# Graph attention on one core: loads a step earlier, another order within a step, additions a step later

## What was changed

SP loads the node numbers for batch `s` rather than `s - 1` in step `s`, and the query rows for batch `s - 1` rather than `s - 2`. On VectorE the additions to `acc` and `den` move from the end of the step of their batch into the next step, between the two first scans and `edge_max`; the query products come before the chain scans, and `mark_targets` follows the chain scans, ahead of the wait for `ps_outer`. On PE the transposed scores come ahead of the windows, and the two small products for `ps_alpha` move from the head of the step to behind them. ScalarE gets one more wait.

```diff
             def loads(s, i, m, on):
                 if on(0):
                     load_idx(mem, sp, src_tiles, s, m, score_ready, 1)
+                if on(0):
+                    wait(sp, onehotT_ready, s - 1)
+                    edges = bass.ds(8 * P * s, 8 * P)
+                    sp.dma_start(rel_wide[:, m % 2, :], mem.rel_flat[:, edges].to_broadcast([P, 8 * P])).then_inc(rel_loaded[m % 2], 16)
                 if on(1):
                     b, par = s - 1, (m - 1) % 2
-                    wait(sp, onehotT_ready, b - 1)
-                    edges = bass.ds(8 * P * b, 8 * P)
-                    sp.dma_start(rel_wide[:, par, :], mem.rel_flat[:, edges].to_broadcast([P, 8 * P])).then_inc(rel_loaded[par], 16)
-                if on(2):
-                    b, par = s - 2, m % 2
                     wait(sp, qe_ready, 2 * (b - 1))
                     sp.sem_inc(q_steps, 1)
...
                     dve.wait_ge(max_ready, c + 1)
+                if on(5):
+
+                    a = s - 5
+                    tight = load_flag(nc, mem.tight, mybir.EngineType.DVE, a)
+                    first = load_bases(nc, mem, mybir.EngineType.DVE, 8 * a, 1)[0]
+                    dve.wait_ge(alpha_ps, a + 1)
+                    dve.sem_inc(add_steps, 1)
...
+                    with dve.If(tight):
+                        dve.wait_ge(windows_ready, 8 * (a + 1))
+                        wait(dve, added, 8 * a)
+                        add(first, True).then_inc(added, 8)
+                    with dve.Else():
...
+                if on(3):
+
                     nc.vector.tensor_tensor(edge_max[:, :, :], tile_of[:, :, :],
                                             ps_max[:, ::P - 1].unsqueeze(2).to_broadcast([both, 2, 9]), ALU.mult).then_inc(edge_max_ready, 1)
                 if on(4):
...
-                if on(3):
-
-                    dve.wait_ge(edge_max_ps, c + 1)
...
                 if on(2):
 
                     b = s - 2
...
                 if on(3):
 
+                    dve.wait_ge(edge_max_ps, c + 1)
...
+                    wait(dve, windows_ready, 8 * (c - 1))
+                    mark_targets(nc, ps_iota, mem.rel, onehot[:, par, :, :], c).then_inc(onehot_ready, 1)
+                if on(3):
+
                     dve.wait_ge(outer_ps, c + 1)
...
-                    wait(dve, windows_ready, 8 * (c - 1))
-                    mark_targets(nc, ps_iota, mem.rel, onehot[:, par, :, :], c).then_inc(onehot_ready, 1)
                 if on(2):
 
-                    dve.wait_ge(prod_ready, 2 * (b + 1))
+                    dve.wait_ge(prod_ready, 2 * (s - 1))
                     nc.vector.tensor_reduce(score[:, m % 2, :], prod[:, :, :].rearrange("e g (k d) -> e (g k) d", d=DH),
                                             AX.X, ALU.add).then_inc(score_ready, 1)
-                if on(4):
-
-                    b = s - 4
-                    tight = load_flag(nc, mem.tight, mybir.EngineType.DVE, b)
...
-            pipeline(dve, BATCHES, 4, 4, batch)
+            pipeline(dve, BATCHES, 5, 4, batch)
...
-                if on(4):
-
-                    b, b_par = s - 4, m % 2
-                    pe.wait_ge(alpha_ready, b + 1)
-                    wait(pe, added, 8 * b)
-                    nc.tensor.matmul(ps_alpha[:, 0:1], mem.expand[:, :], alpha[0:HEADS, :], start=True, stop=True)
-                    nc.tensor.matmul(ps_alpha[:, 1:2], mem.ident[0:HEADS + 1, :], alpha[:, :], start=True, stop=True).then_inc(alpha_ps, 1)
...
                     nc.tensor.matmul(ps_diff, mem.ident[:, :], score[:, par, :], start=False, stop=True).then_inc(diff_ps, 1)
+                if on(2):
+
+                    pe.wait_ge(score_ready, s - 1)
+                    pe.sem_inc(product_steps, 1)
+                    nc.tensor.transpose(ps_score, score[:, m % 2, :], mem.ident[:, :]).then_inc(score_ps, 1)
+                if on(4):
+
+                    pe.wait_ge(alpha_ready, b + 1)
+                    wait(pe, added, 8 * b)
+                    nc.tensor.matmul(ps_alpha[:, 0:1], mem.expand[:, :], alpha[0:HEADS, :], start=True, stop=True)
+                    nc.tensor.matmul(ps_alpha[:, 1:2], mem.ident[0:HEADS + 1, :], alpha[:, :], start=True, stop=True).then_inc(alpha_ps, 1)
                 if on(4):
 
                     pe.wait_ge(total_copied, b + 1)
...
-                if on(2):
-
-                    pe.wait_ge(score_ready, s - 1)
-                    pe.sem_inc(product_steps, 1)
-                    nc.tensor.transpose(ps_score, score[:, m % 2, :], mem.ident[:, :]).then_inc(score_ps, 1)
...
                     act.wait_ge(ref_ready, c + 1)
+                    wait(act, alpha_ready, c)
                     nc.scalar.activation(gap[:, :], chain[:, 0, 8 * mc:8 * mc + 1], ACT.Relu,
```

More of the change, by code:

```diff
@@ L546, in batch, with add @@
                     dve.wait_ge(max_ready, c + 1)
+                if on(5):
[4 more added lines that the diff above has]
+                    dve.sem_inc(add_steps, 1)
+                    def add(base, scaled):
+                        for sums, rows, at in ((mem.acc, P, 0), (mem.den, HEADS + 1, 1)):
+                            window, extra = sums[:, bass.ds(base, P)], ps_win[0:rows, at * P:(at + 1) * P]
+                            if scaled:
+                                last = nc.vector.scalar_tensor_tensor(window, window, ps_alpha[0:rows, at:at + 1], extra, ALU.mult, ALU.add)
+                            else:
+                                last = nc.vector.tensor_tensor(window, window, extra, ALU.add)
+                        return last
+                    with dve.If(tight):
[3 more added lines that the diff above has]
+                    with dve.Else():
+                        bases = load_bases(nc, mem, mybir.EngineType.DVE, 8 * a, 8)
+                        for k in range(8):
+                            dve.wait_ge(windows_ready, 8 * a + k + 1)
+                            wait(dve, added, 8 * a + k)
+                            add(bases[k], k == 0).then_inc(added, 1)
+                if on(3):
                     nc.vector.tensor_tensor(edge_max[:, :, :], tile_of[:, :, :],
@@ L581, in batch @@
                 if on(3):
+                    dve.wait_ge(edge_max_ps, c + 1)
+                    before = 8 * mc if mc else 32
+                    if mc == 0:
+                        nc.vector.tensor_copy(chain[:, 0, 0:1], chain[:, 0, 32:33])
+                    nc.vector.tensor_tensor_scan(chain[:, 0, 8 * mc + 1:8 * mc + 9], mem.penalty[:, bass.ds(c, 1), 0:8].rearrange("h o k -> h (o k)"),
+                                                 ps_edge_max[:, 10:18], chain[:, 0, before:before + 1], ALU.add, ALU.max)
+                    nc.vector.tensor_tensor_scan(chain_flat[:, 40 + 8 * mc:49 + 8 * mc][:, ::-1],
+                                                 mem.penalty[:, bass.ds(c, 1), 8:17].rearrange("h o k -> h (o k)"),
+                                                 ps_edge_max[:, 1:10][:, ::-1], -BIG, ALU.add, ALU.max).then_inc(chain_ready, 1)
+                    wait(dve, windows_ready, 8 * (c - 1))
+                    mark_targets(nc, ps_iota, mem.rel, onehot[:, par, :, :], c).then_inc(onehot_ready, 1)
+                if on(3):
                     dve.wait_ge(outer_ps, c + 1)
@@ L675, in batch @@
                 if on(4):
+                    b, b_par = s - 4, m % 2
                     tight_b = load_flag(nc, mem.tight, mybir.EngineType.PE, b)
```

## What the kernel has to compute

```python
def _L0_gnn_ref(X, rows, cols, W_in, b_in, Wq, bq, Wk, bk, Wv, bv):
    ...
    score = jnp.einsum('edh,edh->eh', q[rows], k[cols])
    m = jax.ops.segment_max(score, rows, num_segments=N)
    p = jnp.exp(score - m[rows])
    denom = jax.ops.segment_sum(p, rows, num_segments=N)
    attn = p / denom[rows]
    out = jax.ops.segment_sum(attn[:, None, :] * v[cols], rows, num_segments=N)
    return out.reshape(N, H)
...
edge_index = jnp.stack([src, dst])
x = _layernorm(x + _L0_gnn_ref(x, src, dst, ...), axis=-1)
```

## Where the time went without the edit

| | before |
|---|---|
| time, median of 3 runs | 11675.07 us |
| the profiled execution, time | 11672.45 us |
| its span in the trace | 11670.6 us |
| POOL busy | 7952.9 us (68%) |
| PE busy | 7372.3 us (63%) |
| DVE busy | 5866.6 us (50%) |
| ACT busy | 1860.2 us (16%) |

### One profiled run, no edit

How to read it: one execution, slowest core, us unless ns; L and a number is a source line. 1 busy time by engine, 2 the same in 40 slices (tenths; PEclk the granted TensorE clock), 3 DMA queues, 4 the chain that set the end, 5 groups by cost and what they waited for, 6 DMA issues and landing times. The chain is left out here.

```text
span 11670.6 us, 143711 instructions
## 1 busy us (share of the span) xinstructions
PE 7372.3 (63%) x28197; PEld 5432.6 (47%) x28198; DVE 5866.6 (50%) x14191; ACT 1860.2 (16%) x4308; POOL 7952.9 (68%) x8330
## 2 busy tenths in 40 slices
PE   5666666666466666656666666566666666666665
PEld 3555555555344444435555555444444434444443
DVE  6555555555644444445666666533333333444444
ACT  1222222222333333331111111000000000000000
POOL 3555555555277777767777777677777767777776
PEclk8777777777555555557777777655555555555555
DMA  5333333333333333333333333222222222222222
GB/s 168 103 105 105 103 106 104 103 105 104 112 88 92 94 92 92 93 86 78 89 89 89 89 89 89 62 60 62 63 62 63 63 58 60 66 66 67 65 66 65
DMA packets 850715, 995.96 MB, mean 85 GB/s; under 512 B 371212, under 2 KB 609590, under 8 KB 850376
## 3 DMA queue, kind: packets, MB, share of 16 engines
q0 software_dynamic: 292864, 654.84, 21.1%
q1 hardware_dynamic: 490872, 305.98, 9.4%
q10 hardware_dynamic: 66640, 32.13, 1.0%
HBM read 899.80 MB, written 59.78 MB: 82 GB/s over the span
## 5 line engine op out<-in xcount | busy, mean ns | idle before, releaser
L405 POOL DMA_INDIRECT c_rows<-rows,idx x3328 | 3143.5, 945 | 1098.8 <-issue 960.4
L1152 PE MATMUL bank<-c_onehot,c_rows 128*128 128x128 f32 x6656 | 2614.1, 497 | 1479.8 <-DMA c_rows<-rows,idx 1318.5
L1114 DVE TENSOR_TENSOR acc<-acc,bank 128x128 f32 x4992 | 1441.4, 289 | 3517.0 <-PE bank L1152 3008.2
L1152 PEld LDWEIGHTS bank<-c_onehot,c_rows 128*128 128x128 f32 x6656 | 1667.5, 312 | 2433.7 <-DMA c_rows<-rows,idx 1880.9
L405 POOL DMA_INDIRECT kv<-kv_rows,idx x1664 | 1573.0, 945 | 1386.2 <-issue 642.5
L405 POOL DMA_INDIRECT w_rows<-rows,idx x1664 | 1570.0, 943 | 672.0 <-issue 505.4
L405 POOL DMA_INDIRECT m_rows<-rows,idx x1664 | 1654.5, 994 | 534.7 <-issue 479.0
L1152 PE MATMUL bank<-w_onehot,w_scaled 128*128 128x128 f32 x3328 | 1294.3, 500 | 782.8 <-ACT w_scaled L1128 733.1
L1152 PEld LDWEIGHTS bank<-w_onehot,w_scaled 128*128 128x128 f32 x3328 | 833.1, 312 | 1248.6 <-ACT w_scaled L1128 1194.4
L662 PE MATMUL bank<-q_win,onehotT 128*128 128x128 f32 x3328 | 774.9, 427 | 593.7 <-DMA q_win<-q_rows 538.9
L662 PEld LDWEIGHTS bank<-q_win,onehotT 128*128 128x128 f32 x3328 | 719.3, 328 | 617.4 <-issue 364.8
(11 more groups left out here) (208 smaller groups left out, 7058.8 us busy)
## 6 DMA issues: line engine op xcount, KB each, us to landing
rel_wide<-rel_flat SPq DMA_DIRECT2D x208, 256.0 KB
w_a<-in_attr SPq DMA_DIRECT2D x208, 256.0 KB
m_resets<-start_pos SPq DMA_DIRECT2D x208, 256.0 KB
c_rows<-rows,idx POOLq DMA_INDIRECT x3328, 2.5
kv<-kv_rows,idx POOLq DMA_INDIRECT x1664, 2.8
w_rows<-rows,idx POOLq DMA_INDIRECT x1664, 2.5
m_rows<-rows,idx POOLq DMA_INDIRECT x1664, 2.5
idx<-in_src_tiles SPq DMA_DIRECT2D x1040, 4.0 KB
```

The lines of the kernel that those rows point to most:

```text
L405: pool.indirect_dma_start(ring[:, slot, :], None, table, bass.IndirectOffsetOnAxis(ap=mem.idx[:, slot:slot + 1], axis=0)).then_inc(mem.gat ...
L1114: nc.vector.tensor_tensor(window, window, mem.bank[bank][:, k % 4 * P:(k % 4 + 1) * P], ALU.add).then_inc(added, 1)
L1152: nc.tensor.matmul(mem.bank[bank][:, k % 4 * P:(k % 4 + 1) * P], source, onehot[:, m % 2, k, :], start=True, stop=True).then_inc(sums_read ...
```

## Measured

Run time went down by 3.4%.

The kernel after takes 11275.46 us, the median of 4 runs (11268.63 to 11280.61), against 11675.35 us before (11674.7 to 11677.5, 4 runs): a ratio of 0.9657 with a 95% interval of 0.964 to 0.9674. The profiled execution took 11268.63 us, with a span of 11266.8 us.

A forecast was written before the change was run, and what follows sets the result against it. VectorE was taken to bound the attention: 7.6 us work + 1.2 turn + 2.3 new waits = 11.1, taken as 11.3 us a step; 2.4 us saved times 208 steps is 500 us. Predicted 11190 us, between 11060 and 11390.

The forecast's parts named there:

- VectorE's wait for the outer product: Attention, each VectorE step: 4.6 us waiting for PE's outer product, late through late query rows; most of it should go.
- two register loads: VectorE's additions: flag and base loads behind a scan's wait, new on its path, about 0.8 us a step.
- The rest of the wait for PE: VectorE's step: about 1 us of waiting for PE remains, as PE's 8.5 us of work nearly equals VectorE's step.
- the uncovered wait for the transposed scores: VectorE's step: a new wait that the additions used to cover, about 0.5 us.
- the loop's turn: VectorE at every fourth step: one piece of idle time up to 5.1 us, kept at 1.2 us a step.
- the 0.2 us that were added for GpSimd: Attention step: terms gave 11.1 us, but 11.3 us was taken, with GpSimd close behind VectorE.
- The prediction's own 500 us: Whole attention: 2.4 us saved a step, times 208 steps, is 500 us.
- The strongest way to slower: Mid-step additions wait for PE; clock falling from 0.75 to 0.5 gives about 14.5 us a step, 11840 us; slower: 0.06.
- GpSimd's gathers: Attention step: eight gathers of 0.945 us with gaps of about 0.3 us take 10 us, close behind VectorE.

## Afterwards

### Why the prediction was right, and which terms were off

The main cause of the gain is that the query rows are loaded a step ahead. Before, in a step taken from the trace, SyncE started their DMA 3.3 us before PE's product of them began; PE stood waiting, 2.6 us a step on average, the outer product stood behind that product in PE's order, and VectorE waited 4.6 us of every 13.7 us step for the outer product. With the query rows alone a step earlier, and nothing else changed, VectorE's wait fell to 2.0 us and the kernel took 11139.8 us beside 11660.4 us, a gain of 521 us; with the node numbers alone early it gained nothing (11661.2 us). The whole change gained 400 us, less than the rows alone.

- That VectorE's wait for the outer product bounds the attention, and that it is due to late query rows, held. With the whole change the wait fell from 4.6 to 1.4 us a step, so most of it went, as forecast. The prediction put both loads together; the node numbers had no part in it, long as ScalarE's wait for them looks (4.2 us a step).
- That the longer wait would be replaced by shorter ones held as well, with most sizes off. Ahead of the additions the prediction had 0.8 us, for two register loads; the wait measured 1.3. The rest of the wait for PE was put at 1.0 us and measured 1.4, the uncovered wait for the transposed scores at 0.5 and measured 0.7. The other way, the loop's turn was kept at 1.2 us and fell to 0.4, and the 0.2 us that were added for GpSimd had no counterpart. So a step takes 11.6 us in place of 11.3, which is most of the 85 us between 11190 and 11275 us. (The prediction's own 500 us give 11175 us; it says 11190.) The errors went both ways and partly cancelled, so that the time came this near is in part luck.
- The wait ahead of the additions is the price of putting them in mid-step. Before, they stood behind the score reduction (1.2 us), and in the trace the additions followed it without a gap; in mid-step they stand behind the wait for a scan, and VectorE stands idle meanwhile. With the two register loads moved to the head of the step the wait went from 1.3 to 0.5 us, and the kernel took 11065.9 us, 210 us less than the change. So the loads themselves cost some 0.85 us, near the 0.8 that was forecast; what the sum lacked is the 0.5 us that stay, where VectorE waits for its own scan. The Trainium skill, "DMA: Bandwidth & Descriptors", section "Latency and other measured facts", gives a register load (`tensor_load`) a floor of some 600 ns; two of them, one after the other, would be an estimated 1.2 us. The 0.85 us that went with the two loads lie below that, so no run here shows the page's figure, though the whole wait, 1.3 us, is near the estimate.
- What the prediction did not see is that the new order and the late additions, as they stand in the change, cost time once the rows are early. The early loads without them took 11151.8 us, 124 us less than the change. With the loads as before the new order and the late additions took 11453.6 us, 219 us less than before. The two gains don't add up because both shorten the same wait for the outer product, from 4.6 to 2.0 us with the early loads, to 2.3 with the new order, to 1.4 with both. On top of the early loads the new order took 0.6 us off that wait and 0.6 off the loop's turn, but put 1.1 us on the wait ahead of the additions and 0.7 on the one for the transposed scores: 0.6 us a step, or some 125 us. About half of what it put on is the register loads: with them moved, the same order is 86 us faster than the early loads alone (11065.9 beside 11151.8 us). So the order as such need not cost; where the register loads stand in it decides.
- The strongest way to slower that the prediction named, a falling clock of PE, did not come: from 1000 to 2000 us the mean granted clock was 0.75 of full speed (2.4 GHz) before, 0.79 after, and 0.81 with the query rows alone early, as PE's waits for the rows went; with the node numbers alone early, where these waits stayed, it was 0.75. The Trainium skill, "TensorE: Matmul & The Clock Gate", section "Loop structure matters more than you think", warns that long waits for a DMA between matmuls leave PE cold. These clocks agree in direction.
- GpSimd's gathers were expected close behind VectorE. They did not bind in any of these kernels: in the fastest, at 10.7 us a step, GpSimd still waited 68.4 of 1000 us for VectorE's weighting of the values, though its own gathers and the gaps between them filled the other 932.

### What to carry to other kernels

When an engine waits for another, follow the wait to the load that started too late, and try that load alone before the order of work is changed too: two cures for one wait need not add up (521 and 219 us alone were 400 together), and the second can bring waits of its own that cost part of what the first gave. Then look for what makes the new wait before the second cure is dropped: here it was two register loads, and with them moved both cures together gave 607 us. To shorten a long wait in the list, such as ScalarE's for the node numbers, is worth nothing if its result is needed only a step later. Register loads for a branch or an address belong where a long instruction of the same engine is running, not behind a wait.

### What was not expected of the hardware

The idle time of VectorE at the loop's turn differs with what stands last in the loop. In the three kernels in whose step the score reduction comes last it was at most 2.4, 2.4 and 3.0 us (the change, its order alone, and the change with the register loads moved); in those that end with the additions and their branch, at most 5.1 us before, and 4.1 to 5.9 us with the early loads. That the long instruction which runs across the turn covers part of it would fit, but wasn't tried by itself.
